# A two-layer attention block and a mixture of experts: weights of six experts fetched during attention, and a ring of eight weight buffers

## The chip, the cores and the metric

The kernel runs on one core of one Trainium2 chip. The metric is the device time of one execution in microseconds (us): the median of three runs. A profile of one more execution is at hand. The core's engines are TensorE (PE, with its weight loads as PEld), VectorE (DVE), ScalarE (ACT) and GpSimd (POOL); SyncE (SP) issues most of the transfers. Sixteen DMA engines carry the transfers of two queues: q1, into which SP issues, and q0, into which POOL issues its indirect gathers and scatters.

## The reference

`x` is [4, 512, 512] in float32. Three steps follow one another, each with a residual sum and a layer norm:

```
x = _layernorm(x + _L0_attn_ref(x, ...))            # causal self-attention, 16 heads of 32, Wq Wk Wv Wo, own layer norm first
x = _layernorm(x + _L0_xattn_ref(x, ctx, ctx))      # causal attention, keys and values are ctx itself, no weights
x = _layernorm(x + _L0_ffn_ref(x, router, gate_proj, up_proj, down_proj))

# the third: 64 experts, each 512 -> 192 -> 512, 8 of them per token, at most 256 tokens an expert
probs = softmax(xf @ router_weight); topw, topi = top_k(probs, 8)
h  = silu(einsum('ecd,edi->eci', xe, gate_proj)) * einsum('ecd,edi->eci', xe, up_proj)
ye = einsum('eci,eid->ecd', h, down_proj)
out = zeros.at[tok].add(ye[slot] * topw)
```

## The kernel before, in words

The program has three phases with a barrier between them: `attention_phase`, `expert_phase`, `final_phase`.

**Attention.** Work is cut into 32 units (b, a, g): batch b of 4, attention a (0 is the self-attention, 1 the attention on `ctx`), group g of four heads. The four groups of (b, 1) are interleaved with those of (b + 1, 0). One list, `STEPS`, sets the order for every engine: `timeline()` gives each step a position (`put`) plus a correction from the table `SHIFT`, sorts them, and each engine walks the sorted list and does its own part of each step. An engine therefore never passes over a step that has to wait. SP's part is the transfers: `load_x`, `residual` (x into `x1`), `load_ctx` (ctx of a batch into `vals`), `load_wo` and `load_wv` (the output and value weights into `w_hi_vo` and `w_lo_vo`, two halves of a float32 that are multiplied in three passes), `norm2` and `places` (the results to DRAM). For the last batch, b = 3, the steps that matter here come in this order in `STEPS`: the self-attention units of batch 3 between units (2, 1, g); `projA` and `projB`, the output projection, in two halves (L776, `pair<-w_hi_vo,xT_hi` and alike); `norm1`; `load_ctx`; and step `k` of unit (3, 1, 0), in which TensorE transposes `vals` (L781, `misc<-ident,vals`), which waits for ctx. Behind it on TensorE stand steps of units (2, 1, 2) and (2, 1, 3) and all of (3, 1, g).

**Experts.** All 64 experts are walked in order. For expert e SP loads `gu` (gate and up weights, 768 KB, L1351) and `dn` (down weights, 256 and 128 KB, L1354 and L1355) into two buffers each, e % 2; before `gu` of expert e it waits for `gu_lo_done` of expert e - 2 and before `dn` for `dn_lo_done` of e - 2. ScalarE copies the weights to their high halves (`gu_hi`, L1452; `dn_hi`), VectorE makes the low halves (`gu_lo`, L1517; `dn_lo`). POOL gathers the 256 token rows (`xe`, L1369, two gathers of 128 rows), four buffers deep, and scatters the weighted result with an addition in DRAM (`residual_sum<-y`, L1377). TensorE turns the tokens (`turn`, L1397, `ps_x<-eident,xe`), then does `inner` (L1403) and `outer` (L1431); ScalarE writes `exT_hi` (L1466), VectorE `exT_lo` (L1527), ScalarE `y` (L1489). The order on the engines is written by hand:

```
            for e in range(E):                  # TensorE
                turn(e + 2); inner(e + 1); outer(e)
            for e in range(E):                  # ScalarE; before it high_gu(0..2), high_x(0..1), ...
                high_x(e + 2); gate(e + 1); high_dn(e + 1); high_h(e + 1); weigh(e); high_gu(e + 3)
            for e in range(E):                  # POOL; before it gather(0..4)
                scatter(e); gather(e + 5)
```

So `turn(e)` waits for `gather(e)` and for `exT_lo` of expert e - 1, and `exT_hi` stands on ScalarE right behind `gu_hi` of the next expert.

Of the kernel before, what the change touches and what calls it, by code (L numbers as in the profile page):

```python
# [29 lines left out]
P = 128  # L30
# [15 lines left out]
UNITS = B * 2 * NC_  # L46
WHOLE = 1.5 * 2 ** 23
# [174 lines left out]
def timeline():  # L222
# [9 lines left out]
    for b in range(B):  # L232
# [92 lines left out]
def kernel_body(nc, x, ctx_in, ln_g, ln_b, Wq, bq, Wk, bk, Wv, bv, Wo, bo, Wr, gate_up, down, out):  # L325
    xg = nc.dram_tensor("x2_and_gates", [TOK + CAP, XROW], F32).ap()
    acc = [nc.dram_tensor(f"residual_sum{i}", [TOK + CAP, D], F32).ap() for i in range(2)]
    halves = nc.dram_tensor("wv_wo_halves", [2, 2, P, NC_ * D], F32).ap()
    with nc.sbuf_tensor("slots", [P, E, CAP // P], I32) as slots:
        attention_phase(nc, x, ctx_in, ln_g, ln_b, Wq, bq, Wk, bk, Wv, bv, Wo, bo, Wr, xg, acc, slots, halves)  # L330
        expert_phase(nc, gate_up, down, xg, acc, slots)
    final_phase(nc, acc, out)


def attention_phase(nc, x, ctx_in, ln_g, ln_b, Wq, bq, Wk, bk, Wv, bv, Wo, bo, Wr, xg, acc, slots, halves):
    with ExitStack() as ctx:
# [7 lines left out]
        xn = sb("xn", [P, NT, D])  # L344
# [5 lines left out]
        xT_hi = sb("xT_hi", [P, NC_, S], F32R)  # L350
        xT_lo = sb("xT_lo", [P, NC_, S], F32R)

        w_hi = {w: sb(f"w_hi_{w}", [P, NC_, D], F32R) for w in ("k", "q", "vo")}
        w_lo = {w: sb(f"w_lo_{w}", [P, NC_, D], F32R) for w in ("k", "q", "vo")}
# [76 lines left out]
        halves_stored = sem("halves_stored")  # L431
        vo_loaded = sem("vo_loaded")
# [142 lines left out]
        def _(sp):  # L575
            def do(kind, n, i):
# [23 lines left out]
                elif kind in ("load_wo", "load_wv"):  # L600
# [50 lines left out]
            sp.wait_ge(gates_stored, B * 16)  # L651
            sp.wait_ge(init_stored, INIT_STORES)
# [633 lines left out]
MIX = I - P  # L1286
GU = 2 * I
# [3 lines left out]
def expert_phase(nc, gate_up, down, xg, acc, slots):  # L1291

    with ExitStack() as ctx:
# [8 lines left out]
        gu = [sb(f"gu{i}", [P, NC_, GU]) for i in range(2)]  # L1302
# [3 lines left out]
        dn = [sb(f"dn{i}", [P, 2, D]) for i in range(2)]  # L1306
# [14 lines left out]

        e_const = sem("e_const")
        gu_loaded = [sem(f"gu_loaded{i}") for i in range(2)]
        dn_loaded = [sem(f"dn_loaded{i}") for i in range(2)]
# [121 lines left out]
        def _(act):  # L1446
            def high_gu(e):
                i = e % 2
                act.wait_ge(gu_loaded[i], (e // 2 + 1) * 16)
                if e >= 2:  # L1450
                    act.wait_ge(gu_done, e - 1)
                act.activation(gu_hi[i][:, :, :], gu[i][:, :, :], ACT.Copy).then_inc(gu_hi_done, 1)  # L1452

            def high_dn(e):
                i = e % 2
                act.wait_ge(dn_loaded[i], (e // 2 + 1) * 32)
                if e >= 2:
                    act.wait_ge(y_filled, e - 1)
                act.activation(dn_hi[i][P - MIX:P, 1, :], dn[i][P - MIX:P, 1, :], ACT.Copy)
                act.activation(dn_hi[i][:, 0, :], dn[i][:, 0, :], ACT.Copy).then_inc(dn_hi_done, 1)  # L1460
# [52 lines left out]
        def _(dve):  # L1513
            def low_gu(e):
                i = e % 2
                dve.wait_ge(gu_hi_done, e + 1)
                dve.tensor_tensor(gu_lo[i][:, :, :], gu[i][:, :, :], gu_hi[i][:, :, :], ALU.subtract).then_inc(gu_lo_done, 1)  # L1517

            def low_dn(e):
                i = e % 2  # L1520
                dve.wait_ge(dn_hi_done, e + 1)
                dve.tensor_tensor(dn_hi[i][0:MIX, 1, :], dn[i][P - MIX:P, 1, :], dn_hi[i][P - MIX:P, 1, :], ALU.subtract)
                dve.tensor_tensor(dn_lo[i][:, :], dn[i][:, 0, :], dn_hi[i][:, 0, :], ALU.subtract).then_inc(dn_lo_done, 1)
# [149 lines left out]
```

## Time and profile before

| what | us |
|---|---|
| median of three runs | 1421.68 |
| the three runs | 1418.47, 1421.68, 1430.12 |
| profiled execution: its time | 1424.08 |
| profiled execution: span from the first to the last instruction | 1422.4 |
| attention phase, start to the slots' last write | 822.4 |
| expert phase, first weight load to the last scatter's issue | 822.7 to 1371.2 |

A row of the table of windows names a stretch by its start and end in us from the span's start, then for each engine its busy time and count of instructions, then TensorE's granted clock (1.00 is full speed), the mean busy share of the 16 DMA engines and the GB/s that they moved. In a timeline a row is the start in us, the duration in us, the engine and line, the operation, what it writes and reads, the count, and in brackets the engine's idle time just before it and what ended that.

### The profile page before, as it was taken

Reading aid. Unit: us, or ns where it says so; the run is one execution under the profiler, and the core shown is the slowest. Engines: PE = TensorE matmul, PEld = TensorE weight load, DVE = VectorE, ACT = ScalarE, POOL = GpSimd, SP = SyncE. Lnnn points to the kernel's source line nnn. Section 1 sums busy time; section 2 is a strip of 40 time slices with the busy share of each in tenths; the row PEclk is TensorE's granted clock in tenths of the full one; section 3 lists DMA queues with packets and bytes.
Section 4 is the critical chain, followed back from the end, with each engine's and each line's share of the span. In section 5 each row is a group of like instructions: output and inputs, shape, how many; then the busy total and the mean of one; then the engine's idle time right before and its main releaser. Section 6 shows DMA issues by size and latency. Waiting matters only on the chain. (4 is left out here: it accounts for less than half of the span.)

```text
span 1422.4 us, 27732 instructions
## 1 busy us (share of the span) xinstructions
PE 1212.6 (85%) x10992; PEld 938.4 (66%) x10992; DVE 1022.6 (72%) x1768; ACT 741.4 (52%) x1094; POOL 654.6 (46%) x671
## 2 busy tenths in 40 slices
PE   4998999999988999988876559999999999999930
PEld 3655665666655666555554459888888889888820
DVE  5667657885688865897877557777777777777727
ACT  4353445453444534544351047777777777777720
POOL 4032124532244322244234037777776778766635
PEclk9999999999999999999997579999999999999975
DMA  7414020111031111110100159999999999999968
GB/s 254 168 59 148 1 90 2 61 61 61 12 113 60 61 60 61 35 31 2 60 5 9 55 206 266 280 273 279 286 274 282 285 274 296 269 280 270 269 109 303
DMA packets 91183, 212.24 MB, mean 149 GB/s; under 512 B 13744, under 2 KB 25008, under 8 KB 88752
## 3 DMA queue, kind: packets, MB, share of 16 engines
q1 hardware_dynamic: 62384, 139.16, 29.5%
q0 software_dynamic: 28672, 71.32, 21.2%
q8 instruction: 88, 1.44, 0.4%
q14 instruction: 39, 0.32, 0.1%
HBM read 153.76 MB, written 56.69 MB: 148 GB/s over the span
## 5 line engine op out<-in xcount | busy, mean ns | idle before, releaser
L1377 POOL DMA_INDIRECT residual_sum<-y,slots x128 | 242.6, 1896 | 121.8 <-ACT y L1489 102.3
L725 POOL TENSOR_SCALAR_AFFINE_SELECT p<-p 128x256 f32<-128x256 f32 x256 | 128.1, 518 | 352.8 <-ACT p L1013 349.4
L1403 PE MATMUL ps_gu<-exT_hi,gu_hi 128*128 128x256 f32 x768 | 224.6, 293 | 0.0
L1112 DVE TENSOR_REDUCE neg_max<-pair 128x2 f32<-128x1024 f32 (+3 forms) x256 | 195.1, 816 | 35.3 <-PE pair L847 34.6
L1403 PE MATMUL ps_gu<-exT_hi,gu_lo 128*128 128x256 f32 x768 | 219.3, 286 | 0.0
L1403 PE MATMUL ps_gu<-exT_lo,gu_hi 128*128 128x256 f32 x768 | 219.1, 285 | 0.0
L1013 ACT ACTIVATE p<-pair 128x1024 f32<-128x1024 f32 (+1 forms) x192 | 158.7, 879 | 104.6 <-PE pair L869 103.9
L1517 DVE TENSOR_TENSOR gu_lo<-gu,gu_hi 128x1536 fp32r<-128x1536 f32 x64 | 112.6, 1759 | 121.7 <-ACT gu_hi L1452 121.7
L1369 POOL DMA_INDIRECT xe<-x_and_gates,slots x128 | 142.3, 1112 | 41.0 <-issue 27.9
L1403 PEld LDWEIGHTS ps_gu<-exT_hi,gu_hi 128*128 128x128 f32 x768 | 150.2, 196 | 0.1
L1403 PEld LDWEIGHTS ps_gu<-exT_lo,gu_hi 128*128 128x128 f32 x768 | 149.3, 194 | 0.0
L1403 PEld LDWEIGHTS ps_gu<-exT_hi,gu_lo 128*128 128x128 f32 x768 | 148.9, 194 | 0.0
L1452 ACT ACTIVATE gu_hi<-gu 128x1536 fp32r<-128x1536 f32 x64 | 95.0, 1485 | 64.0 <-DMA gu<-in_gate_up 63.7
L1397 PE MATMUL ps_x<-eident,xe 128*128 128x128 f32 x512 | 78.2, 298 | 40.5 <-DVE exT_lo L1527 24.7
L1397 PEld LDWEIGHTS ps_x<-eident,xe 128*128 128x128 f32 x512 | 69.3, 211 | 58.8 <-issue 34.7
L1431 PE MATMUL ps_y<-dn_hi,h_hi 128*128 128x512 f32 x256 | 101.3, 396 | 2.0 <-DVE h_lo L1545 2.0
L1431 PE MATMUL ps_y<-dn_hi,h_lo 128*128 128x512 f32 x256 | 100.8, 394 | 0.0
L887 PE MATMUL o_bank<-p,vals 128*32 128x512 f32 (+3 forms) x1024 | 88.1, 444 | 1.2 <-POOL p L725 1.2
L1527 DVE TENSOR_TENSOR exT_lo<-ps_x,exT_hi 128x1024 fp32r<-128x1024 f32 x64 | 78.4, 1224 | 7.1 <-ACT exT_hi L1466 5.1
L1489 ACT ACTIVATE y<-ps_y,gate_col 128x512 f32<-128x512 f32 x128 | 79.9, 675 | 4.5 <-PE ps_y L1431 4.5
L1481 ACT ACTIVATE h_hi<-h 128x512 fp32r<-128x512 f32 x64 | 40.5, 632 | 77.9 <-DVE h L1539 77.5
L1466 ACT ACTIVATE exT_hi<-ps_x 128x1024 fp32r<-128x1024 f32 x64 | 64.8, 1012 | 6.6 <-PE ps_x L1397 6.6
(216 smaller groups left out, 2773.7 us busy)
## 6 DMA issues: line engine op xcount, KB each, us to landing
gu<-in_gate_up SPq DMA_DIRECT2D x64, 768.0 KB, 8.0
dn<-in_down SPq DMA_DIRECT2D x64, 256.0 KB, 4.2
dn<-in_down SPq DMA_DIRECT2D x64, 128.0 KB, 5.6
w_hi_vo<-wv_wo_halves SPq DMA_DIRECT2D x7, 1024.0 KB, 4.8
w_lo_vo<-wv_wo_halves SPq DMA_DIRECT2D x7, 1024.0 KB, 7.9
xn<-in_x SPq DMA_DIRECT2D x4, 1024.0 KB, 5.2
x<-in_x SPq DMA_DIRECT2D x4, 1024.0 KB, 10.7
residual_sum<-zeros SPq DMA_DIRECT2D x16, 256.0 KB, 5.3
```

Of the source, the lines that this page charges most:

```text
L725: last = pool.affine_select(out=corner, in_=corner, compare_op=ALU.is_ge, fill=0.0, base=0, pattern=[[0, 2], [1, P]], channel_multiplier=-1)
L887: last = nc.tensor.matmul(o_bank[j * DH:(j + 1) * DH, S - width:S], v[:, kb, head * DH:(head + 1) * DH], probs[i][n % 2][:, j, at:at + wid ...
L1013: act.activation(probs[i][n % 2][:, heads(h), :], pair_of("T", n, i, h)[:, :, 0:width], ACT.Exp, scale=SCALE).then_inc(exped, 1)
L1112: last = dve.tensor_reduce(neg_max[n % 2][:, qi, heads(h)], pair_of("S", n, i, h)[:, :, at:at + width], AX.X, ALU.max, negate=True)
L1369: pool.indirect_dma_start(xe[i][:, t, :], None, xg, bass.IndirectOffsetOnAxis(ap=slots[:, e, t:t + 1], axis=0)).then_inc(gathered[i], 16)
L1377: pool.indirect_dma_start(acc[e % 2], bass.IndirectOffsetOnAxis(ap=slots[:, e, t:t + 1], axis=0), y[e % 2][:, t, :], None, compute_op=ALU. ...
L1397: last = nc.tensor.transpose(ps_x[:, c, t * P:(t + 1) * P], xe[e % 4][:, t, c:D:NC_], ident[:, :])
L1403: last = nc.tensor.matmul(dst, s, m, start=(n == 0), stop=(n == len(ops) - 1))
L1431: last = nc.tensor.matmul(ps_y[:, t, :], s, m, start=(n == 0), stop=(n == len(ops) - 1))
L1452: act.activation(gu_hi[i][:, :, :], gu[i][:, :, :], ACT.Copy).then_inc(gu_hi_done, 1)
L1489: last = act.activation(y[e % 2][:, t, :], ps_y[:, t, :], ACT.Identity, scale=gate_col[e % 4][:, t, :])
L1517: dve.tensor_tensor(gu_lo[i][:, :, :], gu[i][:, :, :], gu_hi[i][:, :, :], ALU.subtract).then_inc(gu_lo_done, 1)
```

## The change

The big tiles of attention (`xn`, `xT_hi`, `xT_lo` and six weight halves) are allocated outside of both phases, and each has a second name, `late_...`, at the same place. In them lie the weights of the first six experts: `weight_stock` puts the six `gu` into `w_hi_k`, `w_lo_k`, `w_hi_q`, `w_lo_q`, `w_hi_vo` and `xn`, and the six `dn`, two to a tile, into `w_lo_vo`, `xT_hi` and `xT_lo`. SP loads them in the attention phase, in a new kind of step, `stock`, for the last batch. In the expert phase the same nine tiles and two further pairs of buffers make a ring of eight for `gu` and for `dn`: the load for expert e waits for expert e - 8.

```
--- before.py
+++ after.py
@@
+STOCK = 6
+RING = STOCK + 2
@@ timeline
+    for i in range(STOCK):
+        put(slot_start(unit(B - 1, 0, NC_ - 1)) + (10.0 if i < 4 else 32.0) + 0.1 * i, "stock", B - 1, i)
@@ attention_phase, SP
+                elif kind == "stock":
+                    if i == 0:
+                        wait_misc(sp, ("k", unit(B - 1, 0, NC_ - 1), 0))
+                        wait_misc(sp, ("q", unit(B - 1, 0, NC_ - 1), 0))
+                    elif i == 4:
+                        sp.wait_ge(proj_filled, B * 2)
+                        sp.wait_ge(ot_lo, B * NC_)
+                    sp.dma_start(gu_stock[i], gate_up[i, :, :].rearrange("(p c) n -> p c n", c=NC_)).then_inc(stock_loaded, 16)
+                    if i == 4:
+                        for e in range(STOCK):
+                            sp.dma_start(dn_stock[e][:, 0, :], down[e, 0:P, :]).then_inc(stock_loaded, 16)
+                            sp.dma_start(dn_stock[e][P - MIX:P, 1, :], down[e, P:I, :]).then_inc(stock_loaded, 16)
@@ expert_phase
-        gu = [sb(f"gu{i}", [P, NC_, GU]) for i in range(2)]
+        gu_stock, dn_stock = weight_stock(late)
+        gu = gu_stock + [sb(f"gu{i}", [P, NC_, GU])[:, :, :] for i in range(RING - STOCK)]
@@ expert_phase, SP
-            for e in range(E):
-                i = e % 2
-                if e >= 2:
-                    sp.wait_ge(gu_lo_done, e - 1)
+            for e in range(STOCK, E):
+                i = e % RING
+                if e >= RING:
+                    sp.wait_ge(gu_lo_done, e - RING + 1)
                 sp.dma_start(gu[i][:, :, :], gate_up[e, :, :].rearrange("(p c) n -> p c n", c=NC_)).then_inc(gu_loaded[i], 16)
-                if e >= 2:
-                    sp.wait_ge(dn_lo_done, e - 1)
+                if e >= RING:
+                    sp.wait_ge(dn_lo_done, e - RING + 1)
                 sp.dma_start(dn[i][:, 0, :], down[e, 0:P, :]).then_inc(dn_loaded[i], 16)
                 sp.dma_start(dn[i][P - MIX:P, 1, :], down[e, P:I, :]).then_inc(dn_loaded[i], 16)
```

The readers of `gu` and `dn` on ScalarE and VectorE take the buffer e % 8 in place of e % 2, and count the loads of a buffer from one less where it was filled during attention. No instruction of TensorE, VectorE, ScalarE or POOL moves.

On SP the stock stands between other loads of the last batch. This is SP's row before the change, from the gates of batch 1 to the result of batch 2 (`x1_1` is written by step `residual`, `vals1` by step `load_ctx`, both of batch 3):

```order
L609 DMA w_lo_vo<-wv_wo_halves 128x2048
L622 DMA x2_and_gates<-gates 128x4x64
L588 DMA x1_1<-in_x 128x4x512
L593 DMA vals1<-in_ctx_2048 128x4x512
L618 DMA x2_and_gates<-x1_0 128x4x512
```

And this is the same stretch of SP with the change (between `xT_hi` and `xn` the rest of the twelve `dn` loads is left out):

```order
L657 DMA x2_and_gates<-gates 128x4x64
L640 DMA late_w_hi_k_49<-in_gate_up 128x1536
L640 DMA late_w_lo_k_50<-in_gate_up 128x1536
L640 DMA late_w_hi_q_51<-in_gate_up 128x1536
L640 DMA late_w_lo_q_52<-in_gate_up 128x1536
L611 DMA x1_1<-in_x 128x4x512
L640 DMA late_w_hi_vo_53<-in_gate_up 128x1536
L643 DMA late_w_lo_vo_54<-in_down 128x512
L644 DMA late_w_lo_vo_54<-in_down 64x512
...
L640 DMA late_xn_57<-in_gate_up 128x1536
L616 DMA vals1<-in_ctx_2048 128x4x512
```

Four `gu` loads now stand ahead of `x1_1`, and fourteen loads (two `gu`, twelve `dn`) ahead of `vals1`; the first of the fourteen waits for `proj_filled` of the last batch, that is for the end of `projB`.

TensorE's row at that place is the same before and after. It shows the end of `projB`, the transposes of `vals` and what stands behind them (names of the kernel with the change):

```order
L812 MATMUL pair<-w_hi_vo,xT_hi 128x512
L812 MATMUL pair<-w_lo_vo,xT_hi 128x512
L812 MATMUL pair<-w_hi_vo,xT_lo 128x512
L817 MATMUL misc<-ident,vals 128x128 x4
L923 MATMUL o_bank<-p,vals 32x256 x4
L905 MATMUL pair<-part_q_hi,part_k_hi 128x512 x4
```

Nothing stands between the projection and the transposes that read `vals`.

## Rows read from the trace of the kernel before

**Rows 1.** Page, part 2: TensorE's busy tenths and the DMA share in 40 slices.

```profile
PE   4998999999988999988876559999999999999930
DMA  7414020111031111110100159999999999999968
```

**Rows 2.** Windows of the expert phase, from turn(5) to turn(63), and one better stretch.

```profile
866.37:1345.69 479.32, 452.48 (x3134) 415.71 (x3133) 361.65 (x523) 355.02 (x522) 349.13 (x232) 0.99 1.02 280
1155.80:1202.70 46.90, 46.38 (x325) 42.61 (x326) 37.38 (x55) 36.97 (x54) 38.18 (x25) 1.00 1.05 290
```

**Rows 3.** Waits of the expert phase, 820 to 1390 us: total, times, longest.

```profile
ACT gu_hi L1452 <- DMA gu<-in_gate_up: 63.7, 38, 27.3
PE ps_x L1397 <- DVE exT_lo L1527: 24.7, 23, 2.5
PE ps_x L1397 <- DMA xe<-x_and_gates,slots: 15.4, 6, 11.2
```

**Rows 4.** Timeline: one late weight load, from ScalarE over VectorE to TensorE.

```profile
1018.69 1.49 ACT L1452 ACTIVATE gu_hi<-gu 128x1536 fp32r<-128x1536 f32 x1 [1.51 <-DMA gu<-in_gate_up]
1020.08 1.01 ACT L1466 ACTIVATE exT_hi<-ps_x 128x1024 fp32r<-128x1024 f32 x1
1022.00 1.22 DVE L1527 TENSOR_TENSOR exT_lo<-ps_x,exT_hi 128x1024 fp32r<-128x1024 f32 x1
1023.37 1.21 PE L1397 MATMUL ps_x<-eident,xe 128*128 128x128 f32 x8 [1.33 <-DVE exT_lo L1527]
```

**Rows 5.** Timeline, TensorE: turn(4) and turn(5).

```profile
858.80 1.12 PE L1397 MATMUL ps_x<-eident,xe 128*128 128x128 f32 x8
866.37 1.12 PE L1397 MATMUL ps_x<-eident,xe 128*128 128x128 f32 x8
```

**Rows 6.** Timeline: turn(22), and the chain from y of expert 19 to gather of 24.

```profile
1006.58 1.21 PE L1397 MATMUL ps_x<-eident,xe 128*128 128x128 f32 x8
1008.28 1.25 ACT L1489 ACTIVATE y<-ps_y,gate_col 128x512 f32<-128x512 f32 x2
1009.80 1.62 POOL L1377 DMA_INDIRECT residual_sum<-y,slots  x1 [0.52 <-ACT y L1489]
1015.92 1.02 POOL L1369 DMA_INDIRECT xe<-x_and_gates,slots  x1 [0.30 <-issue]
```

**Rows 7.** DMA issues, 1015.9 to 1016.0 us: the gather's time to landing, us.

```profile
xe<-x_and_gates,slots POOLq DMA_INDIRECT x1, 6.5
```

**Rows 8.** DMA queues, 900 to 1300 us: packets, MB, share of 16 engines; issues.

```profile
q0 software_dynamic: 21872, 54.42, 56.4%
q1 hardware_dynamic: 17750, 56.90, 44.9%
...
gu<-in_gate_up SPq DMA_DIRECT2D x49, 768.0 KB, 8.1
```

**Rows 9.** Timeline: ctx of batch 3 issued; the projection's end; the transposes of `vals`.

```profile
628.76 0.37 SPq L593 DMA_DIRECT2D vals<-in_ctx  x1
...
657.02 0.39 PE L776 MATMUL pair<-w_hi_vo,xT_lo 128*128 128x512 f32 x1
657.25 0.60 PE L781 MATMUL misc<-ident,vals 128*128 128x128 f32 x4
```

**Rows 10.** Windows in which loads or stores of SP's queue run alone.

```profile
10.00:20.00 10.00, 3.32 (x12) 2.15 (x12) 3.30 (x6) 5.53 (x6) 0.56 (x1) 1.00 1.06 388
690.00:695.00 5.00, 4.35 (x51) 3.15 (x51) 2.63 (x6) 2.33 (x3) 1.53 (x4) 1.00 1.03 379
```

**Rows 11.** Windows after the projection, 657 to 690 us.

```profile
657.00:670.00 13.00, 11.81 (x162) 6.97 (x164) 10.47 (x23) 10.56 (x16) 6.87 (x11) 1.00 0.01 2
670.00:680.00 10.00, 8.65 (x105) 5.71 (x98) 9.30 (x14) 4.14 (x7) 8.01 (x6) 1.00 0.01 2
```

**Rows 12.** Timeline, TensorE: the end of an idle stretch and a matmul 4 us later.

```profile
644.02 2.05 PE L953 MATMUL misc<-tmp 128*128 128x128 f32 x8 [4.34 <-DVE tmp L1262]
...
648.00 0.63 PE L776 MATMUL pair<-w_hi_vo,xT_lo 128*128 128x512 f32 x1
```

More of the change, by code:

```diff
@@ L46 @@
 UNITS = B * 2 * NC_
+MIX = I - P
+GU = 2 * I
+STOCK = 6
+RING = STOCK + 2
 WHOLE = 1.5 * 2 ** 23
@@ L328, in kernel_body, with weight_stock, attention_phase @@
     halves = nc.dram_tensor("wv_wo_halves", [2, 2, P, NC_ * D], F32).ap()
-    with nc.sbuf_tensor("slots", [P, E, CAP // P], I32) as slots:
-        attention_phase(nc, x, ctx_in, ln_g, ln_b, Wq, bq, Wk, bk, Wv, bv, Wo, bo, Wr, xg, acc, slots, halves)
-        expert_phase(nc, gate_up, down, xg, acc, slots)
-    final_phase(nc, acc, out)
-def attention_phase(nc, x, ctx_in, ln_g, ln_b, Wq, bq, Wk, bk, Wv, bv, Wo, bo, Wr, xg, acc, slots, halves):
+    with ExitStack() as ctx:
+        slots = ctx.enter_context(nc.sbuf_tensor("slots", [P, E, CAP // P], I32))
+        big, late = {}, {}
+        for name, dt in ([(f"w_{half}_{w}", F32R) for w in ("k", "q", "vo") for half in ("hi", "lo")] +
+                         [("xT_hi", F32R), ("xT_lo", F32R), ("xn", F32)]):
+            at = nc.sbuf_base
+            big[name] = ctx.enter_context(nc.sbuf_tensor(name, [P, NC_, D], dt))
+            late[name] = nc.alloc_sbuf_tensor_at(f"late_{name}", [P, NC_, D], F32, offset=at)
+        attention_phase(nc, x, ctx_in, ln_g, ln_b, Wq, bq, Wk, bk, Wv, bv, Wo, bo, Wr, xg, acc, slots, halves, big, late, gate_up, down)
+        expert_phase(nc, gate_up, down, xg, acc, slots, late)
+    final_phase(nc, acc, out)
+def weight_stock(late):
+    flat = {name: tile[:, :, :].rearrange("p c n -> p (c n)") for name, tile in late.items()}
+    gu = [flat[name][:, 0:NC_ * GU].rearrange("p (c n) -> p c n", n=GU) for name in
+          ("w_hi_k", "w_lo_k", "w_hi_q", "w_lo_q", "w_hi_vo", "xn")]
+    dn = [flat[name][:, lo:lo + 2 * D].rearrange("p (c n) -> p c n", n=D) for name in
+          ("w_lo_vo", "xT_hi", "xT_lo") for lo in (0, 2 * D)]
+    return gu, dn
+def attention_phase(nc, x, ctx_in, ln_g, ln_b, Wq, bq, Wk, bk, Wv, bv, Wo, bo, Wr, xg, acc, slots, halves, big, late, gate_up, down):
     with ExitStack() as ctx:
@@ L348, in attention_phase @@
         suffix = sb("suffix", [P, NT, D])
[L350 to L354, printed above, removed]
+        w_hi = {w: big[f"w_hi_{w}"] for w in ("k", "q", "vo")}
+        w_lo = {w: big[f"w_lo_{w}"] for w in ("k", "q", "vo")}
+        gu_stock, dn_stock = weight_stock(late)
         part = {(w, p, i): sb(f"part_{w}_{p}{i}", [P, S], F32R) for w in "kq" for p in ("hi", "lo") for i in range(3)}
@@ L431, in attention_phase @@
         halves_stored = sem("halves_stored")
+        stock_loaded = sem("stock_loaded")
         vo_loaded = sem("vo_loaded")
@@ L1285, with expert_phase @@
 RT = CAP // P
-MIX = I - P
-GU = 2 * I
 AHEAD_X = 5
-def expert_phase(nc, gate_up, down, xg, acc, slots):
+def expert_phase(nc, gate_up, down, xg, acc, slots, late):
     with ExitStack() as ctx:
@@ L1301, in expert_phase @@
         gate_col = [sb(f"gate_col{i}", [P, RT, 1]) for i in range(4)]
-        gu = [sb(f"gu{i}", [P, NC_, GU]) for i in range(2)]
+        gu_stock, dn_stock = weight_stock(late)
+        gu = gu_stock + [sb(f"gu{i}", [P, NC_, GU])[:, :, :] for i in range(RING - STOCK)]
         gu_hi = [sb(f"gu_hi{i}", [P, NC_, GU], F32R) for i in range(2)]
         gu_lo = [sb(f"gu_lo{i}", [P, NC_, GU], F32R) for i in range(2)]
-        dn = [sb(f"dn{i}", [P, 2, D]) for i in range(2)]
+        dn = dn_stock + [sb(f"dn{i}", [P, 2, D])[:, :, :] for i in range(RING - STOCK)]
         dn_hi = [sb(f"dn_hi{i}", [P, 2, D], F32R) for i in range(2)]
@@ L1320, in expert_phase, with loads @@
         ps_y = ctx.enter_context(nc.psum_tensor("ps_y", [P, RT, D], F32))
+        def loads(e):
+            return e // RING + (1 if e % RING >= STOCK else 0)
         e_const = sem("e_const")
-        gu_loaded = [sem(f"gu_loaded{i}") for i in range(2)]
-        dn_loaded = [sem(f"dn_loaded{i}") for i in range(2)]
+        gu_loaded = [sem(f"gu_loaded{i}") for i in range(RING)]
+        dn_loaded = [sem(f"dn_loaded{i}") for i in range(RING)]
         gathered = [sem(f"gathered{i}") for i in range(4)]
@@ L1448, in high_gu @@
                 i = e % 2
[L1449 removed]
+                if loads(e):
+                    act.wait_ge(gu_loaded[e % RING], loads(e) * 16)
                 if e >= 2:
                     act.wait_ge(gu_done, e - 1)
[L1452 removed]
+                act.activation(gu_hi[i][:, :, :], gu[e % RING], ACT.Copy).then_inc(gu_hi_done, 1)
             def high_dn(e):
                 i = e % 2
[L1456 removed]
+                if loads(e):
+                    act.wait_ge(dn_loaded[e % RING], loads(e) * 32)
                 if e >= 2:
                     act.wait_ge(y_filled, e - 1)
[L1459 to L1460 removed]
+                act.activation(dn_hi[i][P - MIX:P, 1, :], dn[e % RING][P - MIX:P, 1, :], ACT.Copy)
+                act.activation(dn_hi[i][:, 0, :], dn[e % RING][:, 0, :], ACT.Copy).then_inc(dn_hi_done, 1)
             def high_x(e):
@@ L1516, in low_gu @@
                 dve.wait_ge(gu_hi_done, e + 1)
-                dve.tensor_tensor(gu_lo[i][:, :, :], gu[i][:, :, :], gu_hi[i][:, :, :], ALU.subtract).then_inc(gu_lo_done, 1)
+                dve.tensor_tensor(gu_lo[i][:, :, :], gu[e % RING], gu_hi[i][:, :, :], ALU.subtract).then_inc(gu_lo_done, 1)
             def low_dn(e):
```

7 lines of the change are left out of this document (4 added, 3 removed).

## The prediction

> **What bounds the kernel now.** I read the slices first [rows 1]: TensorE is nearly full until slice 19, dips where attention ends and the experts begin, and is full again until the end of the expert phase. The DMA engines are the other way round: almost idle in attention, full in the expert phase. The change moves 6 x 1152 KB of weights from the full stretch into the idle one and makes the weight buffers eight deep. So two places count: the loop of the experts, and the place in attention into which the loads are put.
>
> The expert loop: from turn(5) at 866.37 to turn(63) at 1345.69 there are 58 experts [rows 2, 5], 479.3 us, 8.26 us each. An expert that waits for nothing takes 7.57 us (turn(4) to turn(5), 858.80 to 866.37). TensorE is busy 452.5 of the 479.3 us [rows 2]. What the rest hangs on is seen in the table of waits [rows 3]: ScalarE waits 63.7 us for `gu`, 27.3 of it once, at the start, so 36.4 us in 37 waits inside the loop; TensorE waits 24.7 us for `exT_lo`. One of these is drawn out in the timeline [rows 4]: `gu` lands 1.51 us late, `gu_hi` starts at 1018.69, `exT_hi` stands behind it, then `exT_lo`, and TensorE's turn starts 1.33 us late. So weights that land late are the wait that ends last now, and the ring takes just this wait away.
>
> **The next wait behind it.** turn(e) also needs gather(e), and that is the end of a chain over two experts: turn(22) starts at 1006.58, when outer(19) is done; y(19) ends at 1008.28 + 1.25 = 1009.53; two scatters and two gathers are issued one after the other on POOL, the last at 1015.92 [rows 6]; it lands 6.5 us later, at 1022.4 [rows 7]. turn(24) can't start before. That is 15.8 us after turn(22), 7.9 us an expert, against 7.57 that TensorE needs. The turn in question started at 1023.37, so the late weights hid this wait by only 1 us. I take 7.9 us as the period once the weights are in time.
>
> The DMA engines point to about the same. In 900 to 1300 us the two queues keep them busy 56.4% + 44.9% = 101% of the time, over 49 loads of `gu` [rows 8], so one expert costs them 400 x 0.449 / 49 = 3.67 us for its weights and 400 x 0.564 / 49 = 4.60 for its tokens, 8.27 in all at a share of 1.00. In the best long stretch six experts pass in 46.9 us, 7.82 each, at a share of 1.05 and 290 GB/s [rows 2]; so these engines can serve 7.8 to 7.9 us an expert, hardly less. Each expert consumed still asks for a load of its own; the stock doesn't lower this rate, it only gives slack. What it lowers is the end: the last load goes out eight experts before the last one and not two, so the last eight or so experts have the gathers to themselves, and I put them at 7.6.
>
> **The expert phase, summed.** 50 experts x (8.26 - 7.9) = 18.0 us, 8 x (8.26 - 7.6) = 5.3 us: **23 us gained**. Bounds: with no wait at all 58 x (8.26 - 7.57) = 40 us; with 8.1 us, between the DMA engines' 8.27 and 7.82, 50 x 0.16 + 5.3 = 13 us. I take 7.9 since both the chain and the best stretch stand near it. The start of the phase gains nothing: SP's first loads are now those of experts 6 and 7, as many bytes at the same moment as those of 0 and 1 before, and TensorE's first wait there, the 11.2 us in the third of [rows 3], is for the first gather. `gu_hi` of expert 0 starts earlier, but `exT_hi` behind it waits for that gather as well.
>
> **The attention phase.** The first four `gu` loads stand behind the gates of batch 1, in a stretch in which the DMA engines are idle [rows 1], and ahead of `x1_1`, which is first needed in the sums behind the projection of [rows 9]; I cost them at nothing. The other fourteen are put ahead of `vals1`, the ctx of batch 3. SP goes through its list in order, and the first of the fourteen waits for the last projection. Before, ctx was issued at 628.76, some 28 us ahead of its use. TensorE's last matmul of the projection starts at 657.02 and the transposes of `vals` follow at 657.25 without a gap [rows 9]. With the change SP wakes only then, so TensorE, which has these transposes next in its list, stands still until ctx has landed, and VectorE and ScalarE soon stand with it.
>
> How long: ahead of ctx lie 2 x 768 KB + 6 x 384 KB = 3.93 MB, then ctx itself, 1.05 MB, together 4.98 MB on an otherwise idle set of engines. Loads of this queue alone ran at 388 and 379 GB/s [rows 10], so 12.8 to 13.1 us, plus about 2 us from issue to the first bytes and from the last to the semaphore (an estimate: 768 KB needs 2 us at 388 GB/s). ctx lands at about 657.4 + 15 = 672.4: **15 us of standing still**. SP's issuing of 15 transfers goes on beside it. The Trainium skill (DMA: Bandwidth & Descriptors, Specifications) gives about 358 GB/s as the limit of HBM for one core. The rows show 388 and 379, so the trace doesn't agree; by the page's figure the 4.98 MB would take 13.9 us, one more.
>
> Two smaller terms. After TensorE had stood for 4.34 us, its matmuls still took 0.63 us each 4 us later [rows 12], not the 0.39 of a full clock [rows 9]: the granted clock was at its lower level, 1.2 GHz and not 2.4. The same after 672.4 costs some 4.5 us at half speed, **2 us**. Against it, VectorE and ScalarE clear their lists while TensorE stands: in 657 to 670 TensorE had 1.2 us idle, in 670 to 680 1.4 us, with VectorE 93% busy there [rows 11]; I let **2 us** come back. Sum: 15 + 2 - 2 = **15 us lost**. Bounds: 12 if 5 us come back (all idle time in these 23 us and half as much after), 19 if nothing does and the loads of 2 KB rows are a fifth slower. Nothing later can hide it: 823 us is the end of attention for every engine.
>
> **Together** 23 gained, 15 lost: 8 us faster. Against the profiled execution's 1424.1 that is 1416, against the median of 1421.7 it is 1414 (that execution lay 2.4 above the median). I give 1415.
>
> **The rivals.**
>
> A, the gathers keep up. Each weight load is early, so nothing bunches, the gathers land in 5.5 us and not 6.5, and the loop goes at TensorE's own 7.57: 40 us gained, 15 lost, 25 faster, **1397**. For it: the two queues' shares aren't at their top (1.02 against 1.05 and 1.06 [rows 2, 10]). Against it: the gather of [rows 6, 7] is late already. Chance 0.2.
>
> B, slower: the gathers take the place of the weights. With loads of several experts allowed at once, q1 never runs dry, and each DMA engine that serves both queues in turn gives the gathers less than now. Tokens need 4.60 us of each expert; the chain is 15.8 us, and every us by which a landing grows costs 0.5 us an expert. From 0.7 us more (16.5 us, 8.26 an expert) the loop gains nothing, and with 1 us more it loses 50 x 0.14 = 7 us, gets 5 back at the end, and attention's 15 stay: 17 slower, **1439**. For it: the token queue needs more of the engines' time than the weights [rows 8]. Against it: `gu` is in flight 8.1 us of 8.26 now, so the gathers have competed with weights nearly all the time already. Chance 0.12. The Trainium skill (DMA: Bandwidth & Descriptors, Queues, rings and completion order) has this rule: each DMA engine goes round the queues that have work, a packet from each in turn. By that rule case B is possible, since a queue that always has work always takes its turn; no row here shows the turns themselves.
>
> C, ctx isn't late: the wait is short or filled, the attention phase ends within 3 us of where it did, and only the gain is seen, 1401. For it: in 670 to 680 us VectorE, not TensorE, is the fuller engine [rows 11]. Against it: the order on SP, the bytes, and the missing gap on TensorE. Chance 0.08.
>
> My own case, 7.8 to 8.1 us an expert and 12 to 19 us in attention, spans 1405 to 1428; chance 0.6.
>
> **How the numbers follow.** Likeliest: 1415. Range for 8 in 10: from A's time, 1397, to 1431, which takes in all of my own case with 3 us of spread and a part of B. The three runs before spread over 12 us, so about 1% (14 us) is what can be told from no change. Faster by over 1% (below 1408): A, C and a little of my own case, 0.3. Slower by over 1%: most of B, 0.1. Between: 0.6.
>
> **What the profile of the changed kernel would show.** (1) SP issues the second part of the stock at about 657.5, and TensorE waits for the DMA of `vals` some 15 us; the slots are written at about 837 and not 822. (2) ScalarE's waits for `gu` are gone in the expert phase, and TensorE waits for `xe` in place of `exT_lo`. (3) 58 experts in about 456 us, the last eight the fastest. (4) DMA share 1.03 to 1.05 and some 288 GB/s until the loads end. I am wrong if (1) is short, if the period lies at 7.6 (A) or above 8.1 (B), or if ScalarE still waits for `gu`, which would mean that the ring runs empty.

## The result, and the profile after

| what | us |
|---|---|
| kernel before, median of 11 runs on the same chip | 1421.8 (1416.9 to 1430.1) |
| kernel after, median of 11 runs | 1415.5 (1413.2 to 1421.1) |
| ratio after to before, 95% interval | 0.9949, 0.9931 to 0.9967 |
| profiled execution of after: its time, its span | 1413.2, 1411.5 |

The change makes the kernel half a per cent faster: 6 us. The interval leaves out 1, but the gain lies within the 1% that was set as the bound of a difference worth the name. Between the two profiled executions the span shrank by 10.9, from 1422.4 to 1411.5: before's lay 2.3 us above its median and after's 2.2 below. That small number is the difference of two large ones. In the slices of after (35 us each, counted from 0) TensorE has 5 in slice 18, where it has 8 in [rows 1], and the DMA share has risen from 0 to 3 there and from 1 to 4 in slice 16, where the first four `gu` are loaded; from slice 25 to 36 the DMA engines are as full as before:

```profile
PE   3998999999988999985788647999999999999930
DMA  7414020111031110403110116999999999999758
```

**Attention ends 18.9 us later.** TensorE's timeline shows the end of the projection, the transposes of `vals` and what comes behind them; these rows answer to [rows 9]:

```profile
656.98 0.40 PE L812 MATMUL pair<-w_hi_vo,xT_lo 128*128 128x512 f32 x1
675.64 1.09 PE L817 MATMUL misc<-ident,vals 128*128 128x128 f32 x4 [18.27 <-DMA vals<-in_ctx]
676.65 1.08 PE L923 MATMUL o_bank<-p,vals 128*32 128x256 f32 x8
...
678.26 0.63 PE L905 MATMUL pair<-part_q_lo,part_k_hi 32*128 32x512 f32 x4
678.69 0.49 PE L905 MATMUL pair<-part_q_hi,part_k_lo 32*128 32x512 f32 x4
679.01 0.40 PE L905 MATMUL pair<-maxT,pick 32*128 32x512 f32 x4
```

In brackets is the idle time ahead of the instruction, 18.27 us, and what ended it: the DMA of `vals`. SP's timeline, with the first two and the last of the fifteen issues, shows why; then the row of the slots' last write on VectorE, at 841.04 where before it stood at 822.16:

```profile
657.40 0.33 SPq L640 DMA_DIRECT2D late_w_hi_vo<-in_gate_up  x1
657.78 0.43 SPq L643 DMA_DIRECT2D late_w_lo_vo<-in_down  x1
...
665.39 0.43 SPq L616 DMA_DIRECT2D vals<-in_ctx  x1
...
841.04 0.29 DVE L1314 SCALAR_TENSOR_TENSOR slots<-slot_ids,pad_ids 128x128 int32<-128x128 f32 x1
```

The windows of the stand-still have columns as in [rows 2]. The `dn` loads fill the first, ctx the last:

```profile
661.00:669.00 8.00, 0.00 (x0) 0.00 (x0) 2.67 (x8) 0.00 (x0) 1.26 (x2) 0.55 1.06 277
669.00:671.00 2.00, 0.00 (x0) 0.00 (x0) 0.00 (x0) 0.00 (x0) 0.00 (x0) 0.50 1.06 332
671.00:673.00 2.00, 0.00 (x0) 0.00 (x0) 0.00 (x0) 0.00 (x0) 0.00 (x0) 0.50 1.00 383
```

ScalarE has nothing to do, and by 669 VectorE and GpSimd have nothing left either. The granted clock falls to its lower level, 1.2 GHz. It is back by 679, 3.4 us after TensorE starts.

**The expert loop is 33.2 us shorter.** One window of the loop, from turn(5) at 888.37 to turn(63) at 1334.50, and one of 100 us within it, against [rows 2]:

```profile
888.37:1334.52 446.15, 443.06 (x3134) 413.54 (x3133) 366.65 (x525) 353.45 (x522) 358.00 (x232) 1.00 1.03 286
...
1000.00:1100.00 100.00, 99.53 (x703) 92.48 (x702) 82.33 (x118) 79.31 (x118) 80.31 (x53) 1.00 1.06 299
```

58 experts take 446.1 us, 7.69 each, and not 479.3. The table of waits of 835 to 1390 us answers to [rows 3] (total, times, longest):

```profile
PE ps_x L1436 <- DMA xe<-x_and_gates,slots: 16.2, 7, 13.4
...
PEld ps_x L1436 <- DMA xe<-x_and_gates,slots: 10.6, 23, 1.4
...
PE ps_x L1436 <- DVE exT_lo L1568: 2.5, 1, 2.5
```

ScalarE's row for `gu` is gone, under each of the seven names that the ring's `gu` buffers have in this table (`gu` and six `late_...`). What TensorE waits for now are the gathered tokens, 13.4 us of it at the first expert, and then often but shortly, mostly seen at its weight load (PEld).

**The sum.** Attention +18.9; from the slots' last write to turn(0) +2.2 (12.55 against 10.36; TensorE's timeline has turn(0) at 853.59); turn(0) to turn(5) +0.9 (34.78 against 33.85); the loop -33.2; behind turn(63) +0.3. Together -10.9, the difference of the spans.

### The profile page after: what moved, and what is told of

Its sections match the earlier page's. It is cut to its first block and busy times, and to the rows that moved or that the text cites. A ratio compares the mean times of both kernels' runs of the same rounds, so it can differ in the third digit from the quotient of the medians.

```text
span 1411.5 us, 27725 instructions
## 1 busy us (share of the span) xinstructions
PE 1206.1 (85%) x10992; PEld 937.7 (66%) x10992; DVE 1026.0 (73%) x1768; ACT 739.8 (52%) x1094; POOL 662.0 (47%) x671
## 5 line engine op out<-in xcount | busy, mean ns | idle before, releaser
L1416 POOL DMA_INDIRECT residual_sum<-y,slots x128 | 255.4, 1995 | 80.6 <-ACT y L1530 60.6
L1408 POOL DMA_INDIRECT xe<-x_and_gates,slots x128 | 138.5, 1082 | 43.2 <-DVE gate_col L1571 22.3
L1514 ACT ACTIVATE silu<-ps_gu 128x256 f32<-128x256 f32 x64 | 24.6, 384 | 90.9 <-PE ps_gu L1442 90.9
L1507 ACT ACTIVATE exT_hi<-ps_x 128x1024 fp32r<-128x1024 f32 x64 | 65.4, 1022 | 12.6 <-PE ps_x L1436 12.6
L875 PE MATMUL pair<-part_k_hi,part_q_hi 32*128 32x128 f32 (+3 forms) x512 | 51.5, 386 | 17.9 <-DVE neg_max L1148 11.7
L875 PEld LDWEIGHTS pair<-part_k_hi,part_q_hi 32*128 32x128 f32 x512 | 26.5, 185 | 51.7 <-issue 35.3
```

The source lines that it names most:

```text
L875: nc.tensor.matmul(banks[j][:, at:at + width], part["q", q_half, n % 3][rows, qi * P:(qi + 1) * P], part["k", k_half, n % 3][rows, 0:width ...
L1408: pool.indirect_dma_start(xe[i][:, t, :], None, xg, bass.IndirectOffsetOnAxis(ap=slots[:, e, t:t + 1], axis=0)).then_inc(gathered[i], 16)
L1416: pool.indirect_dma_start(acc[e % 2], bass.IndirectOffsetOnAxis(ap=slots[:, e, t:t + 1], axis=0), y[e % 2][:, t, :], None, compute_op=ALU. ...
```

## The experiments

Two theories stood at the start. **Theory 1**: the depth of the ring makes the gain in the loop, and ctx's place behind the stock in SP's list makes the loss in attention. **Theory 2**: the bytes loaded early make the gain. Then came the question what bounds the loop once the weights are in time. "Loop" is turn(5) to turn(63), 58 experts, and "slots" the last write of `slots`, both from the timelines of each run's profile. Between kernels with the same attention part the slots were written anywhere from 819.6 to 824.9, so a few us there mean nothing. e1 to e4 and e9 to e11 ran on one chip, e5 to e8 on a second and e12 on a third; across them the ratios are the better measure. The ratios are to the runs of the kernel before that were made beside each kernel (medians 1421.8 to 1424.9).

| kernel | median us | ratio to before, 95% | slots | slots to turn(0) | turn(0) to turn(5) | loop, us an expert |
|---|---|---|---|---|---|---|
| before | 1421.8 | | 822.2 | 10.4 | 33.9 | 8.26 |
| after | 1415.5 | 0.9949 (0.9931 to 0.9967) | 841.0 | 12.6 | 34.8 | 7.69 |
| e1 ctx first | 1395.9 | 0.9814 (0.9796 to 0.9833) | 822.4 | 12.5 | 34.8 | 7.73 |
| e2 ring alone | 1403.4 | 0.9860 (0.9836 to 0.9884) | 824.9 | 11.2 | 37.5 | 7.81 |
| e3 stock alone | 1438.8 | 1.0124 (1.0094 to 1.0155) | 842.9 | 8.0 | 33.8 | 8.21 |
| e4 ctx at projection | 1406.1 (one run) | | 828.6 | 12.1 | 34.6 | 7.80 |
| e5 depth 3 | 1391.7 | 0.9768 (0.9731 to 0.9805) | 820.6 | 7.9 | 35.2 | 7.77 |
| e6 depth 4 | 1390.0 | 0.9759 (0.9729 to 0.9788) | 819.7 | 7.9 | 34.2 | 7.80 |
| e7 hold first loads | 1389.0 | 0.9755 (0.9731 to 0.9780) | 820.3 | 8.0 | 35.0 | 7.75 |
| e8 dn after ctx | 1408.6 (one run) | | 834.0 | 12.7 | 34.2 | 7.74 |
| e9 gather six ahead | 1383.0 | 0.9702 (0.9671 to 0.9732) | 821.9 | 7.9 | 35.3 | 7.57 |
| e10 before, six ahead | 1423.2 | 0.9995 (0.9974 to 1.0016) | 819.8 | 11.7 | 35.4 | 8.22 |
| e11 ring of three alone | 1395.6 | 0.9793 (0.9757 to 0.9829) | 819.6 | 11.3 | 33.8 | 7.79 |
| e12 three and six | 1384.2 | 0.9741 (0.9714 to 0.9769) | 821.3 | 10.6 | 34.6 | 7.57 |

### e1: ctx ahead of the stock's second part

```
-        put(slot_start(unit(B - 1, 0, NC_ - 1)) + (10.0 if i < 4 else 32.0) + 0.1 * i, "stock", B - 1, i)
+        put(slot_start(unit(B - 1, 0, NC_ - 1)) + (10.0 if i < 4 else 35.0) + 0.1 * i, "stock", B - 1, i)
```

> The second part of the stock (two gu, twelve dn) goes out behind the load of ctx of the last batch and not ahead of it; all else as in the changed kernel. My theory: the 18.3 us for which TensorE stood waiting for vals were only that load's place in SP's list. ctx is issued at about 629 us again, the wait is gone, the slots are written at about 822 us and not 841, and the expert phase stays as fast (7.7 us an expert): 18 to 19 us faster than the changed kernel, 1396 to 1398 us. The rival, that the stock's bytes themselves disturb attention or that VectorE is the bound behind the projection, has at least 5 us of the loss stay: 1402 us or more.

1395.9 us, 19.5 less than after. The wait for `vals` is gone and attention ends at 822.4, where it did before. The same bytes are loaded in the same phase; only one load has changed places with fourteen. So the loss was ctx's place in SP's list, and neither the stock's traffic nor the first four `gu` loads cost anything that shows above the few us by which such executions differ.

### e2 and e3: each half alone

e2 has no stock and a ring of eight for all 64 experts; e3 has the stock but waits as with two buffers.

```
e2:
-            for e in range(STOCK, E):
+            for e in range(E):
e3:
-                if e >= RING:
-                    sp.wait_ge(gu_lo_done, e - RING + 1)
+                if e >= STOCK:
+                    sp.wait_ge(gu_lo_done, e - 1)
```

> No stock: nothing is loaded in attention, and the expert phase begins with the loads of experts 0 to 7 into the ring of eight. Theory 1, the depth of the ring makes the gain: 7.7 us an expert as in the changed kernel, attention ends at 822 us as before, the first gathers may land up to 3 us later beside 9.4 MB of loads, so 1390 to 1400 us. Theory 2, the gain comes from the 7 MB (6 x 3.67 us of the DMA engines' time) that leave the full stretch: then the loop goes at 8.2 us again once all engines are full, and the time is 1415 to 1422 us.

> The stock as in the changed kernel, but the load for expert e waits for the low halves of expert e - 2, as before the change, and not of e - 8; so never more than two experts' weights are under way. Theory 1 (depth): from expert 6 or so on the loop is that of the kernel before, 8.2 us an expert; gain in the expert phase about 6 x 0.6 = 4 us, loss in attention 18 us, so 1432 to 1438 us. Theory 2 (fewer bytes): the expert phase keeps most of its 30 us and the time is 1415 to 1420 us.

The ring alone keeps 26.5 of the loop's 33.2 us (7.81 an expert) at no cost in attention that shows; the stock alone keeps 3.2 (8.21) and has the whole cost. Theory 2 falls: with 7.1 MB less to load (6 x 1152 KB) but no deeper ring, all that follows the slots' last write takes 594.0 us in place of 600.2, 6 us less and not 30. (In the kernel before, the loads of experts 0 to 5 are all issued ahead of turn(5) but for the last `dn`, so the loop as it is counted here hardly had their bytes.) In the table of waits of e3, 835 to 1390 us, ScalarE waits for `gu` again, and TensorE for `exT_lo`:

```profile
PE ps_x L1436 <- DVE exT_lo L1568: 25.5, 31, 2.7
...
ACT gu_hi L1492 <- DMA gu<-in_gate_up: 12.8, 12, 2.8
```

The second row is one of the seven names of the ring's buffers. Over all seven, and inside the loop alone, ScalarE waits 34.2 us in 37 waits, nearly what it waited before (36.4 in 37).

One number in e3 was a hint: from the slots to turn(0) it needs 8.0 us and not 12.5. With two-deep waits SP issues no load at the phase's start, and the first two gathers land in 3.8 and 4.6 us. In after they need 7.4 and 9.1 (below, e7).

### e4: ctx in time, but issued only at the projection

e1, and `load_ctx` of the last batch waits for `proj_filled`, so that ctx is issued when after issues its first of fifteen loads.

```
+                    if b == B - 1:
+                        sp.wait_ge(proj_filled, B * 2)
```

> ctx of the last batch goes out ahead of the second part of the stock, but SP waits for the end of the last projection first, as the stock does. It splits the 18.3 us of standing still into the late start and the bytes ahead of ctx. If both add: ctx alone landed 5.2 us after its issue in the kernel before, so TensorE stands 5 to 6 us from about 657.3, the bytes ahead were worth 12 to 13 us, and the slots are written 5 to 7 us later than 822 us, at 828 or 829.

TensorE waits 5.7 us. So of after's 18.3 at most 5.7 are the late wake-up itself, what ctx costs if asked for only then, and at least 12.6 are the 3.93 MB ahead of it. The 5.7 hold some bytes of the loads behind ctx too: from 656.4 us, the end of the projection, to 662.0 the engines moved 262 GB/s, 1.47 MB, and ctx has 1.05.

### e8: the twelve dn loads behind ctx

After, with the two `gu` alone ahead of ctx.

```
                     if i == 4:
-                        for e in range(STOCK):
-                            ...
+    (in load_ctx, behind the load of vals)
+                    if b == B - 1:
+                        for e in range(STOCK):
+                            ...
```

> The kernel after, with only the two gu loads of the stock's second part ahead of ctx in SP's list, and the twelve dn loads behind it. Ahead of ctx stand 2 x 0.79 MB and the rest of what the stand-still held. If the dn loads with their short rows were what moved slowly (277 GB/s against 383), TensorE stands 8.5 to 9.5 us in place of 18.3; if every byte costs alike, 10 to 11 us. The rest of the kernel as after; span 9 us shorter, about 1402 to 1403 us.

TensorE waits 10.4 us; this is e8's row in the table of waits, 640 to 700 us:

```profile
PE misc L817 <- DMA vals<-in_ctx: 10.4, 1, 10.4
```

By that number the twelve `dn` loads cost 18.3 - 10.4 = 7.9 us for 2.36 MB, 299 GB/s, and the time falls in the other theory's span (10 to 11 us). But the 10.4 us are not those of ctx and the two `gu` alone. In e8 the `dn` loads stand right behind ctx, and the engines began them before the last of ctx was in: from 655.4 us, the end of the projection, to 665.8 they moved 312 GB/s, 3.24 MB, where the three loads have 2.62. The other 0.62 MB are worth 1.6 us at 385 GB/s; without them the wait would have been an estimated 8.8 us, in the span of the theory that `dn` is slow. These windows of e8, in which only `dn` loads are left, show it directly:

```profile
667.00:669.00 2.00, 2.00 (x20) 1.01 (x20) 0.69 (x1) 1.67 (x3) 0.00 (x0) 0.50 1.06 241
669.00:671.00 2.00, 2.00 (x20) 0.54 (x16) 0.00 (x0) 0.96 (x2) 0.00 (x0) 0.58 1.07 248
```

What is left of 10.4 us beside 3.24 MB at 385 GB/s (8.4 us) is a fixed part of 2.0 us, from the wake-up to the first bytes and from the last to the semaphore; e4 gives 1.9 (5.7 less 3.8 for 1.47 MB). In after nothing stands behind ctx, so 18.3 - 2.0 - 6.8 (2.62 MB) = 9.5 us are left for the `dn` loads, 249 GB/s; the windows of after give them 263 to 277. By 385 GB/s they would have cost 6.1 us.

"Short rows" was the wrong reason, though. The counts of packets of two stretches of after, 662 to 668 us (`dn`) and 672 to 673.5 us (ctx), show it:

```profile
DMA packets 892, 1.58 MB, mean 263 GB/s; under 512 B 126, under 2 KB 126, under 8 KB 891
```

```profile
DMA packets 282, 0.58 MB, mean 386 GB/s; under 512 B 1, under 2 KB 1, under 8 KB 282
```

ctx is moved in packets of 2 KB as well (0.58 MB in 282), at 386 GB/s. What differs are the 126 packets under 512 B, about 16 for each load. If a 2 KB packet costs each engine what it does in the second stretch (16 x 1.5 us / 282 = 0.085 us), then 766 of them fill 65 of the 16 x 6 = 96 us in the first, and some 0.25 us would be left for each small one. As a price of small packets that can't be general. The kernel before has many of them in the first window of [rows 10], 10 to 20 us, at full speed:

```profile
DMA packets 2386, 3.88 MB, mean 388 GB/s; under 512 B 549, under 2 KB 549, under 8 KB 2386
```

At 0.25 us each, 549 would fill 137 of the 160 us of that window. No experiment with fewer, larger `dn` loads was made. So it is shown that the `dn` loads are slow, and open why.

### e5 and e6: how deep must the ring be?

e1, with waits as in a ring of three and of four.

```
-                if e >= RING:
-                    sp.wait_ge(gu_lo_done, e - RING + 1)
+                if e >= STOCK:
+                    sp.wait_ge(gu_lo_done, e - 2)        # e6: e - 3
```

> Base: the kernel e1_ctx_first (stock, ring of eight, ctx ahead of the stock's second part; 1395.9 us). Changed alone: in the expert phase a load of expert e waits until expert e - 3 has let its buffer go (as a ring of three would), where e1 waits for e - 8 and the kernel before for e - 2. Theory 1 (what counts is that a weight load has more than its landing time, 8 to 9 us, in hand): one expert more, 8 us, covers that, and the loop comes near the deep ring's, 7.73 to 7.85 us an expert, 1396 to 1403 us. Rival (every buffer of slack counts, since the gathers, scatters and weights of several experts are evened out over the ring): half way between the two, 8.0 us an expert, about 58 x 0.27 = 16 us above e1, 1408 to 1412 us.

> Same base and same edit with a wait for expert e - 4. Theory 1: no difference to e1 and none of note to depth three, 7.70 to 7.75 us an expert, 1394 to 1398 us. Rival: still a few us above e1, 7.85 us an expert, about 1402 us.

1391.7 and 1390.0: a ring of three is not worse than one of eight, but 4 to 6 us better. Its loop goes at 7.77 an expert, as e1's 7.73 within what executions differ (7.69 to 7.80 over after, e1, e4 and e8, whose loop is the same). Over e5's loop the table of waits has no row in which ScalarE waits for a `gu`. So one buffer more than two covers the landing time of a load, and the other five do nothing for the loop. The surplus over e1 was not expected, and neither theory has it. It lies at the start of the phase: slots to turn(0) 7.9 against 12.5 us. With waits three deep SP's load of expert 6 waits for `gu_lo` of expert 3, so no weight load competes with the first gathers. This is what e7, run beside them, tests by itself.

### e7: no weight load beside the first gathers

e1, ring of eight, with one wait at the head of SP's part of the expert phase.

```
+            sp.wait_ge(gathered[0], 16 * RT)
             for e in range(STOCK, E):
```

> Base e1_ctx_first. Changed alone: SP waits for the first expert's gather to land before it issues the first weight load of the expert phase (experts 0 to 5 are in the ring by then). Theory (the 4.5 us that the start of the phase takes more than in e3_stock_alone, 12.5 against 8.0 us from the written slots to expert 0's end of transposes, are the weight loads of experts 6 and on that move beside the first gathers): slots to turn 0 about 8 us, the loop unchanged, 1390 to 1392 us. Rival (the DMA engines bound the loop, so that bytes not moved at the start are moved later): 1395 to 1397 us, as e1.

1389.0 us, 6.9 less than e1; slots to turn(0) 8.0 us, 4.5 less. Of the 5.5 us between the two profiled executions 2.1 more lie in attention, where the kernels are equal, and the loop is 0.8 longer. These are the rows of the issues of the first gathers, of after (843.5 to 845 us) and of e7 (820.5 to 825 us), the last number being the time to landing:

```profile
xe<-x_and_gates,slots POOLq DMA_INDIRECT x2, 8.3
```

```profile
xe<-x_and_gates,slots POOLq DMA_INDIRECT x2, 4.1
```

These gathers took twice as long to land beside weight loads. That is rival B's mechanism at its full size, in the one place where TensorE has nothing else to do. The Trainium skill (DMA: Bandwidth & Descriptors, Queues, rings and completion order) says that a DMA engine takes packets of the queues in turn; the doubled landing agrees with it, though no row shows the turns.

### e9 and e10: the gathers one expert earlier

```
-AHEAD_X = 5
+AHEAD_X = 6
```

e9 is e7 with this line, e10 the kernel before with this line.

> Base e7_hold_first_loads (1389.0 us). Changed alone: AHEAD_X 6 in place of 5, so POOL issues the gathers of expert e + 6, not e + 5, behind the scatters of e; the gather then has a whole expert, 7.6 us, more to land. Theory (the last wait of the loop is the chain y of e - 5, scatters, gathers, landing, with the turn two experts later; TensorE's waits for xe of some 30 us in the matmul and weight-load rows together are this): the loop goes at TensorE's own 7.57 to 7.62 us an expert, 439 to 442 us from turn 5 to turn 63 and not 449, time 1379 to 1383 us. Rival (the DMA engines, at a share of 1.05 and 300 GB/s, are the bound, and the waits for xe are only where this shows): the waits go back to gu or stay with xe, 7.70 to 7.75 us an expert, 1387 to 1389 us.

> The kernel before with AHEAD_X 6 in place of 5 alone; two weight buffers. Theory (weights, not gathers, are what ends last in the kernel before): 8.2 to 8.3 us an expert, 1419 to 1424 us. Rival (the late gathers have a good share in the kernel before too): 8.0 us an expert, 1406 us.

e9 takes 1383.0 us, and its loop goes at exactly TensorE's own 7.573 us an expert. A window of it, and its row of TensorE's waits for tokens in 820 to 1390 us (total, times, longest), all of them before turn(5):

```profile
1000.00:1100.00 100.00, 100.00 (x711) 94.40 (x710) 82.98 (x123) 80.75 (x121) 81.06 (x54) 1.00 1.06 305
```

```profile
PE ps_x L1437 <- DMA xe<-x_and_gates,slots: 11.8, 2, 8.8
```

So the gathers' chain was the next wait, and the DMA engines were not the bound: at a share of 1.06 they now move 305 GB/s. An expert's second gather takes even longer to land, 7.88 us in the mean over experts 9 to 55 and 7.05 in after, but it has the time. In e10 the same line does nothing (0.9995), since there the weights are late. This is its row of waits, 820 to 1390 us, beside the 63.7 us of [rows 3]:

```profile
ACT gu_hi L1452 <- DMA gu<-in_gate_up: 61.9, 41, 27.3
```

### e11 and e12: without the stock

e11 is e2 (no stock) with waits for e - 3; e12 is e11 with `AHEAD_X = 6`.

```
-                if e >= RING:
-                    sp.wait_ge(gu_lo_done, e - RING + 1)
+                if e >= 3:
+                    sp.wait_ge(gu_lo_done, e - 2)
```

> e2_ring_alone (no stock in attention) with loads that wait for expert e - 3, as with three buffers. Theory (one buffer more than two is all that the loop wants): as e2_ring_alone, 7.75 to 7.85 us an expert, 1400 to 1405 us, though nothing is loaded in attention and six of nine buffers are idle. Rival (without the stock the depth has to carry the crowded start, where first gathers and loads come together): 1408 us or more.

> e11_ring_of_three_alone (no stock in attention, loads that wait for expert e - 3; 1395.6 us) with AHEAD_X 6 in place of 5. Theory (one weight buffer and one gather more are what the loop wants; the stock adds nothing to it but an uncrowded start, some 3 us): 7.57 to 7.62 us an expert, 1383 to 1388 us, 1 to 5 us above e9_gather_six_ahead. Rival (with gathers a whole expert earlier the weights, three deep, come late now and then, and the deep ring has its use after all): 7.7 us an expert or more, 1391 us or more.

e11 takes 1395.6 us, some 8 less than the ring of eight without stock; it was expected to be equal. 3.7 us of that are turn(0) to turn(5), 33.8 against 37.5; up to there TensorE waits 17.0 us for `xe` in e2 and 12.1 in e11. Eight buffers let SP put the weights of more experts beside the first gathers than three do; that this is the cause is argued and not shown. 5.3 us lie in attention, where the kernels are equal, and are the difference of two executions. e12 takes 1384.2 us, 1.3 above e9; by the ratios it is 0.4% slower, with intervals that overlap. Loads three deep and gathers six ahead give, within the spread, all that the ring of eight and the stock give with gathers six ahead, and nothing is loaded in attention. e12 and e9 beat the kernel before (by 2.6% and 3.0%) and the change (by some 31 and 32 us).

## Why the prediction was right, and where it was not

The time was right, 1415 forecast and 1415.5 measured, and the two mechanisms in it were the right ones. That it came so near is in part luck. The loop gave 10.2 us more than forecast; attention took 3.9 and the start of the phase 3.1 more, and these errors run against each other: 10.9 us between the profiled executions where 8 were forecast, and 6.3 between the medians.

**Attention, 15 us forecast, 18.9 measured.** The mechanism was the one named, and e1 shows it by taking it away. Mis-sized was the stand-still, 18.3 us and not 15. The `dn` loads are the reason: the sum had them at 388 GB/s, 6.1 us, and they took 8.5 to 9.5 (277 to 249 GB/s). The 2 us from issue to the first bytes and from the last to the semaphore had no row behind them (how long 768 KB take to move says nothing of it), but they held: 2.0 and 1.9 us (e8, e4). The second rate of the forecast, 379 GB/s, is a window of stores: the issues before it, at 688.71 and 689.12 us, write `x_and_gates` and `residual_sum`. The upper bound of 19 had the right thing in it, slow loads and nothing coming back. The half clock behind the stand-still was there for 3.4 us, which loses 1.7. What VectorE and ScalarE gave back can't be read off: the slots come 18.9 us later after a stand-still of 18.3, and kernels with the same attention part differ by up to 5.3 us there. By the 358 GB/s of the Trainium skill (DMA: Bandwidth & Descriptors, Specifications) the term would have come out at an estimated 16, nearer, but for another reason than the one shown: ctx itself ran at 383, so the trace doesn't agree with that limit here.

**The loop, 23 us forecast, 33.2 measured.** Theory 1 of the depth was right (e2, e5), and so was the next wait, for `xe` (e9). Mis-sized was the period, 7.9 us an expert for 7.69. Its source is the chain of [rows 6, 7], 15.8 us over two experts. The same chain of after, in a timeline of ScalarE, TensorE and POOL:

```profile
1020.30 1.12 PE L1436 MATMUL ps_x<-eident,xe 128*128 128x128 f32 x8
...
1020.88 1.25 ACT L1530 ACTIVATE y<-ps_y,gate_col 128x512 f32<-128x512 f32 x2
...
1028.37 1.08 POOL L1408 DMA_INDIRECT xe<-x_and_gates,slots  x1 [0.30 <-issue]
```

```profile
xe<-x_and_gates,slots POOLq DMA_INDIRECT x1, 6.7
```

turn(22) at 1020.30, landing of gather(24) at 1028.37 + 6.7 = 1035.1: 14.8 us, 7.4 an expert, less than TensorE's 7.57. The landing did grow, as rival B has it, from 6.42 to 7.05 us for an expert's second gather, in the mean over experts 9 to 55. But `y` now starts 0.58 us behind turn(22), where in [rows 6] it started 1.70 behind, because ScalarE is no longer held up by late `gu`. In the mean over the same experts, turn to the end of `y` shrank from 2.8 to 1.7 us. I had read the next wait's chain in a stretch that held the delay of the wait about to be removed. With 14.8 the gathers are late only where a landing is long, so most turns, 34 of 58, come within 7.6 us of the last.

**"These engines can serve 7.8 to 7.9 us an expert, hardly less"** was wrong. They served 7.69 in after at 299 GB/s, and 7.573 in e9 at 305. The loop of before offered them less than they can take, at a share of 1.02 that I read as nearly full. The 8.27 us that an expert was said to cost them were only the time that passed for each load of `gu`, 8.16 us, times the share; the same sum over 900 to 1200 us of e9 (59.4% and 46.3% of 7.57 us) gives 8.0. 1.06 is the highest in any window of 100 us here.

**"The start of the phase gains nothing"** was right in that it gained nothing; it lost 3.1 us (2.2 and 0.9). Of the 2.2 us, 2.1 are those by which the second gather of expert 0 lands later: 9.1 us after its start for 7.0, while the first needs 7.4 both times. The argument "as many bytes at the same moment" looked at the first two loads only. The third `gu` load now goes out 4.5 us after the slots' last write (845.58 us), where before it went out 8.3 us after it. And 1.1 of the 2.1 us lie in the issue itself. These rows are of after, then of before:

```profile
843.79 1.76 DVE L1558 TENSOR_TENSOR gu_lo<-late_w_hi_k,gu_hi 128x1536 fp32r<-128x1536 f32 x1 [2.46 <-ACT gu_hi L1492]
844.31 2.09 POOL L1408 DMA_INDIRECT xe<-x_and_gates,slots  x1 [0.30 <-issue]
825.43 0.97 POOL L1369 DMA_INDIRECT xe<-x_and_gates,slots  x1 [0.30 <-issue]
```

Expert 0's weights are there at once, so VectorE makes its `gu_lo` just when POOL issues this gather, and POOL's instruction takes 2.09 us for 0.97. In the kernel before the same `gu_lo` stands at 828.67, and there it is the fifth gather, at 829.21, that takes 2.04. That the two overlap each time is seen; no experiment moved one of them. e7 shows that holding the weight loads back gives 4.5 us.

**The first four gu loads at nothing**: right, as e1 shows.

**The rivals.** A was near for the loop (7.69 against its 7.57, and 7.59 over the last seven experts), but not for its reason: the landings grew, and did not shrink to 5.5 us. Its 1397 us fell: the loop gave 33 and not 40, and attention and the start took 22 and not 15. B's contention exists, 0.6 us a landing in the loop, and is outweighed there; its 1 us was not reached. C fell: the wait for ctx was there in full.

**The signs named**: (1) SP's second part at 657.40, a wait of 18.3 us, slots at 841, not 837; (2) as said; (3) 446 us and not 456, the last eight fastest; (4) share 1.03 over the loop, 1.05 to 1.06 until the loads end, but 297 to 300 GB/s and not 288.

## What to carry to other kernels

A queue that is worked off in order makes everything behind a load that waits as late as this load: before loads are put into idle time, ask what stands behind them in the same list and when that is needed. A buffer too few costs a wait at many turns; here one more cured it, and further ones only let loads run ahead beside whatever shares the DMA engines. When a wait is to be removed, read the next one's chain in a stretch where the first wait didn't strike, or take its delay out of the chain.

## What the hardware showed that I had not expected

- The share of the DMA engines is no measure of what they have left: 280 GB/s at 1.02, 299 at 1.05 to 1.06, and 305 at 1.06, with the same kinds of transfers in each.
- A load asked for on idle engines cost TensorE 5.7 us for 1.05 MB (e4): 2.7 for its bytes at 388 GB/s, some 2 fixed, and 1.1 for bytes of the loads behind it, which the engines began before its last ones were in.
- Loads of 128 and 256 KB one behind the other ran at 241 to 277 GB/s, one of 1 MB with packets of the same 2 KB at 383 to 386.
- A gather's issue on POOL took 2.04 to 2.09 us and not 0.97 where VectorE made a `gu_lo` beside it.
- The first two gathers of 128 rows landed in 4.1 us alone and in 8.3 us beside weight loads (medians).
